# Two phases of a macaron block merged into one pass of slots, with Q recomputed from reloaded u1 and the attention output kept feature-major

**Profile.** How to read it: one execution, slowest core, us unless ns; L and a number is a source line. 1 busy time by engine, 2 the same in 40 slices (tenths; PEclk the granted TensorE clock), 3 DMA queues, 4 the chain that set the end, 5 groups by cost and what they waited for, 6 DMA issues and landing times.

```text
span 1588.7 us, 24637 instructions; the slowest of 8 cores (1565.0 to 1588.7 us)
## 1 busy us (share of the span) xinstructions
PE 1419.5 (89%) x8069; PEld 666.3 (42%) x8224; DVE 1138.3 (72%) x1810; ACT 327.7 (21%) x713; POOL 121.5 (8%) x229
## 2 busy tenths in 40 slices
PE   0456999999999999999999999959889899999998
PEld 0123444444444444444444444424444344444543
DVE  1365778778777788777788775447667688887885
ACT  2012332322333322323323323200000000000000
POOL 2000000000000000000000000010000000000000
PEclk9778999999999999999999999979999999999999
DMA  9968646554566655555645642079999999999984
GB/s 243 181 152 146 133 120 124 135 134 106 133 139 133 117 123 137 123 122 132 136 105 132 140 100 60 21 199 207 200 217 204 205 234 252 234 237 224 245 194 125
DMA packets 320477, 250.42 MB, mean 158 GB/s; under 512 B 276000, under 2 KB 276000, under 8 KB 318304
## 3 DMA queue, kind: packets, MB, share of 16 engines
q1 hardware_dynamic: 289920, 138.45, 46.9%
q0 software_dynamic: 30432, 110.38, 23.8%
HBM read 106.17 MB, written 83.89 MB: 120 GB/s over the span
## 4 chain that ended last, share of the span: by engine, by line
PE 78%; DMA 12%; DVE 5%; issue 3%; ACT 1%; SPq 1%; DVEq 0%; ACTq 0%
PE pR L428 38%; PE pF L428 23%; PE pR L475 13%; DMA u2fm<-u 6%; DMA u0fm<-u 4%; PE pR L504 1%; PE pK L458 1%; DVE kvz L301 1%; DMA wo<-wfT 1%; DVE st L261 1%; DMA attnfm<-attn 1%; DMA xt<-x 1%; PE pK L507 1%; DVE st L262 1%; DVE y L288 1%
## 5 line engine op out<-in xcount | busy, mean ns | idle before, releaser
L428 PE MATMUL pF<-sw,u0fm 128*128 128x512 bf16 x993 | 243.3, 395 | 92.4 <-DMA u0fm<-u 90.6
L428 PE MATMUL pR<-sw,u2fm 128*128 128x512 bf16 x998 | 238.3, 390 | 28.7 <-DMA u2fm<-u 24.1
L428 PE MATMUL pF<-wo,attnfm 128*128 128x512 bf16 x990 | 230.5, 381 | 11.1 <-DMA attnfm<-attn 7.6
L428 PE MATMUL pR<-wv,u1fm 128*128 128x512 bf16 x1023 | 231.2, 379 | 6.5 <-DVE phiQ L314 6.4
L428 PE MATMUL pR<-wk,u1fm 128*128 128x512 bf16 x997 | 230.0, 379 | 1.5
L475 PE MATMUL pR<-u1fm,wq 128*128 128x512 bf16 x988 | 224.5, 379 | 7.3 <-issue 5.8
L371 ACT ACTIVATE ln<-mv,epsc 128x1 f32<-128x1 f32 x192 | 56.6, 295 | 708.2 <-DVE mv L365 499.6
L428 PEld LDWEIGHTS pF<-sw,u0fm 128*128 128x128 bf16 x1024 | 103.0, 101 | 222.8 <-issue 111.4
L428 PEld LDWEIGHTS pR<-sw,u2fm 128*128 128x128 bf16 x1024 | 101.6, 100 | 157.8 <-issue 45.7
L428 PEld LDWEIGHTS pR<-wv,u1fm 128*128 128x128 bf16 x1024 | 100.0, 98 | 127.9 <-issue 7.8
L428 PEld LDWEIGHTS pR<-wk,u1fm 128*128 128x128 bf16 x1024 | 100.2, 98 | 120.8
(11 more groups left out here) (59 smaller groups left out, 1113.2 us busy)
## 6 DMA issues: line engine op xcount, KB each, us to landing
xt<-x SPq DMA_DIRECT2D x64, 512.0 KB, 5.4
y1scr<-y POOLq DMA_DIRECT2D x64, 512.0 KB, 5.9
xt<-y1scr POOLq DMA_DIRECT2D x64, 512.0 KB, 5.5
out<-y SPq DMA_DIRECT2D x64, 512.0 KB, 4.9
qscr<-phiQ POOLq DMA_DIRECT2D x64, 256.0 KB, 6.5
phiQ<-qscr POOLq DMA_DIRECT2D x16, 1024.0 KB, 7.8
wo<-wfT SPq DMA_DIRECT2D x8, 512.0 KB, 9.6
wq<-wqT POOLq DMA_DIRECT2D x1, 2048.0 KB, 19.1
```

What stands on the lines that cost most here:

```text
L428: mm = e.matmul(dst, lhs(c), w_sb[:, c, h * 512:(h + 1) * 512], start=(c == 0), stop=(c == 7))
```

**Timings so far.**

- time, median of 3 runs: 1602.35 us (1591.33 to 1608.75)
- span of the profiled execution, its slowest core: 1588.7 us (cores: 1565.0 to 1588.7)
- PE (matmul) busy: 1419.5 us, 89% of the span
- DVE busy: 1138.3 us, 72%
- ACT busy: 327.7 us, 21%
- moved by DMA: 250.42 MB, mean 158 GB/s

**Computes.**

```python
def _layernorm(x, axis=-1, eps=1e-5):
    m = jnp.mean(x, axis=axis, keepdims=True)
    v = jnp.var(x, axis=axis, keepdims=True)
    return (x - m) / jnp.sqrt(v + eps)

# x: (32, 2048, 1024) f32, all weights (1024, 1024); 16 heads of 64; phi(x) = elu(x) + 1
def ffn(x, weight):
    return jnp.einsum('bsi,oi->bso', x, jnp.sign(weight))

def attn(x, Wq, bq, Wk, bk, Wv, bv, Wo, bo):
    Q = phi(heads(x @ Wq.T + bq)); K = phi(heads(x @ Wk.T + bk)); V = heads(x @ Wv.T + bv)
    KV = jnp.einsum('bhnd,bhne->bhde', K, V)
    out = jnp.einsum('bhnd,bhde->bhne', Q, KV)
    norm = jnp.einsum('bhnd,bhd->bhn', Q, K.sum(axis=2))[..., None] + 1e-6
    return merge_heads(out / norm) @ Wo.T + bo

x = x + 0.5 * ffn(_layernorm(x), ffn_weight)
x = x + attn(_layernorm(x), ...)
x = x + 0.5 * ffn(_layernorm(x), ffn_weight)
```

**Modification.** All work of a tile is done in one loop of slots. In slot i a core does the first feed-forward of tile i+3, the K and V projections of tile i, the K-times-V sum of tile i-1, a quarter of the Q projection (256 features for 512 tokens) for group (i-15)//4, a quarter of the attention product of the group a slot later, the output projection of tile i-20 and the second feed-forward of tile i-22. phi(Q) is no longer stored: the feature-major u1 is stored and loaded again. The attention product is computed feature-major: two 512-column matmuls give numerator and denominator, ScalarE inverts the denominator by Ln and Exp, and one DMA transpose per tile falls away. The K-times-V product is done over pairs of heads (8 matmuls of 128 columns, and 8 of one column for the sum of K). PSUM is now three pairs of banks, each used two to three times in a slot, and two banks for K times V. The order in which the weights are loaded is new; `wqo` first holds the eight f32 chunks of the feed-forward weight. In the cut diff below the removed lines of the loops are left out, since the kernel above shows them.

```diff
-NG = NT // 4
-NH = 16
 HD = 64
 LN_EPS = 1e-5
 ATT_EPS = 1e-6
-NX = 6
-LS = 7
-LA = 6
-LF = 5
+NX = 4
+NY = 5
+NU = 4
+LF = 3
+LX = LF + 2
+LQ = NJ - 1
+LN = LQ + 1
+LA = LN + 4
+LO = LA + 2
...
+    u1scr = nc.dram_tensor("u1scr", [NT, P, D], BF16, kind="Internal").ap()
...
+        pA = es.enter_context(nc.psum_tensor("pA", [P, 2, 512], F32))
+        pB = es.enter_context(nc.psum_tensor("pB", [P, 2, 512], F32))
+        pC = es.enter_context(nc.psum_tensor("pC", [P, 2, 512], F32))
+        pKV = es.enter_context(nc.psum_tensor("pKV", [P, 8, P], F32))
+        pZ = pC[:, 0, 0:8]
...
+        SLOTS = range(-LX, NT + LO + 1)
...
             load_x(0)
...
+            load_wf(0)
+            load_wf(1)
             load_x(1)
+            for c in range(2, 6):
+                load_wf(c)
+            load_x(2)
+            load_wf(6)
+            load_wf(7)
+            load_x(3)
...
+                if NX <= a + 1 < NT:
+                    e.wait_ge(vU1, a + 2 - NX)
+                    e.wait_ge(dY1o[(a + 1) % NX], 16 * ((a + 1) // NX))
+                    load_x(a + 1)
...
+            e.wait_ge(sSw, 5)
             e.dma_start(out=wk[:, :, :], in_=wkT.rearrange("(c p) d -> p c d", p=P)).then_inc(gWk, 16)
+            e.dma_start(out=bk1[:, :], in_=bk[0:1, :].broadcast_to([P, D])).then_inc(gBk, 16)
             e.dma_start(out=wv[:, :, :], in_=wvT.rearrange("(c p) d -> p c d", p=P)).then_inc(gWv, 16)
+            e.wait_ge(sSw, 8)
             for i in SLOTS:
...
                 f = i + LF
                 if 0 <= f < NT:
...
+                    e.wait_ge(vY1, f + 1)
+                    e.dma_start(out=y1scr[f], in_=xt[:, f % NX, :]).then_inc(dY1o[f % NX], 16)
+                    e.wait_ge(dU1T[f % NU], 16 * (f // NU + 1))
+                    e.dma_start(out=u1scr[f], in_=u1fm[:, f % NU, :, :].rearrange("p c n -> p (c n)")).then_inc(
+                        dU1o[f % NU], 16)
+                if 3 <= i < 11:
+                    c = i - 3
+                    e.dma_start(out=wq[:, c, :], in_=wqT[c * P:(c + 1) * P, :]).then_inc(gWq, 16)
+                    e.dma_start(out=wo[:, c, :], in_=woT[c * P:(c + 1) * P, :]).then_inc(gWo, 16)
+                r = i - LQ + 4
+                if 0 <= r < NT:
+                    if r >= 8:
+                        e.wait_ge(tQ, 8 * (r // 4 - 1))
+                    e.wait_ge(dU1o[r % NU], 16 * (r // NU + 1))
+                    e.dma_start(out=u1q[:, (r // 4) % 2, r % 4, :, :].rearrange("p c n -> p (c n)"),
+                                in_=u1scr[r]).then_inc(dQi[r % 8], 16)
+                t = i - LA + 1
+                if 0 <= t < NT:
+                    if t >= NY:
+                        e.wait_ge(dOut[t % NY], 16 * (t // NY))
+                    e.wait_ge(dY1o[t % NX], 16 * (t // NX + 1))
+                    e.dma_start(out=yt[:, t % NY, :], in_=y1scr[t]).then_inc(dY1i[t % NY], 16)
...
         vn = [0]
...
             ins.then_inc(vC, 1)
...
         def _(v):
...
             for i in SLOTS:
...
+                o = i - 1 - LO
+                if 0 <= o < NT:
+                    v.wait_ge(tF2, o + 1)
+                    v.scalar_tensor_tensor(yt[:, o % NY, :], flat(pC), 0.5, yt[:, o % NY, :],
+                                           ALU.mult, ALU.add).then_inc(vY3, 1)
+                f = i + LF
+                if 0 <= f < NT:
+                    v.wait_ge(tF, f + 1)
+                    v.scalar_tensor_tensor(xt[:, f % NX, :], flat(pA), 0.5, xt[:, f % NX, :],
+                                           ALU.mult, ALU.add).then_inc(vY1, 1)
+                z = i - 1
+                if 0 <= z < NT:
+                    v.wait_ge(tKV, z + 1)
+                    if z % NJ == 0:
+                        v.tensor_copy(zacc[:, :], pZ).then_inc(vZ, 1)
+                    else:
+                        v.tensor_tensor(zacc[:, :], pZ, zacc[:, :], ALU.add).then_inc(vZ, 1)
+                    v.wait_ge(vZ, z + 1)
+                    if z % NJ == NJ - 1:
+                        s = z // NJ
+                        if s == 0:
+                            v.wait_ge(gMem, 6)
+                            v.wait_ge(gBias, 64)
+                        if s >= 1:
+                            v.wait_ge(tN, 2 * NJ * s)
+                        vsync(v, v.tensor_tensor(bz[:, :, :], bvb[:, :, :],
+                                                 zacc[:, :].unsqueeze(2).broadcast_to([P, 8, HD]), ALU.mult))
+                        for r in (0, HD):
+                            v.tensor_tensor(kvz[r:r + HD, :, r:r + HD], pKV[r:r + HD, :, r:r + HD],
+                                            bz[r:r + HD, :, :], ALU.add)
+                        v.tensor_copy(zrep[0:HD, :, 0:HD], zacc[0:HD, :].unsqueeze(2).broadcast_to([HD, 8, HD]))
+                        v.tensor_copy(zrep[HD:P, :, HD:P],
+                                      zacc[HD:P, :].unsqueeze(2).broadcast_to([HD, 8, HD])).then_inc(vKvz, 1)
+                if 0 <= f < NT:
+                    v.wait_ge(vY1, f + 1)
+                    bn_two(v, 1, xt[:, f % NX, :])
+                    if f >= 2:
+                        v.wait_ge(sR2, f - 1)
+                    aggr(v, 1, mv2[:, f % 2, :]).then_inc(vMv2, 1)
+                if 0 <= i < NT:
+                    if i == 0:
+                        v.wait_ge(gBk, 16)
+                        v.tensor_scalar(bk1[:, :], bk1[:, :], 1.0, None, ALU.add).then_inc(vBk, 1)
+                        v.wait_ge(vBk, 1)
+                    for h in range(2):
+                        v.wait_ge(tK, 2 * i + h + 1)
+                        v.tensor_tensor(kb[:, h * 512:(h + 1) * 512], pB[:, h, :],
+                                        bk1[:, h * 512:(h + 1) * 512], ALU.add).then_inc(vKb, 1)
+                if 0 <= f < NT:
+                    v.wait_ge(sR2, f + 1)
+                    if f >= 2:
+                        v.wait_ge(dU1T[(f - 2) % NU], 16 * ((f - 2) // NU + 1))
+                    v.tensor_scalar(u1[:, f % 2, :], xt[:, f % NX, :], mv2[:, f % 2, 0:1], rs2[:, f % 2, :],
+                                    ALU.subtract, ALU.mult).then_inc(vU1, 1)
+                if 0 <= i < NT:
+                    v.wait_ge(sEK, i + 1)
+                    vsync(v, v.tensor_scalar(ek[:, :], ek[:, :], 1.0, None, ALU.min))
+                    v.tensor_tensor(ek[:, :], ek[:, :], kb[:, :], ALU.max).then_inc(vPhiK, 1)
+                t = i - LA
+                if 0 <= t < NT:
+                    v.wait_ge(dY1i[t % NY], 16 * (t // NY + 1))
+                    v.tensor_tensor(yt[:, t % NY, :], yt[:, t % NY, :], bob[:, :], ALU.add).then_inc(vYb, 1)
+                n = i - LN
+                if 0 <= n < NT:
+                    if n >= 8:
+                        v.wait_ge(tA, 4 * (n // 4 - 1))
+                    v.wait_ge(sRd, 2 * n + 1)
+                    v.tensor_tensor(attnfm[:, (n // 4) % 2, 2 * (n % 4), :], pB[:, 1, :], rd[:, 0, :],
+                                    ALU.mult).then_inc(vAt, 1)
+                q = i - LQ
+                if 0 <= q < NT:
+                    if q == 0:
+                        vsync(v, v.tensor_scalar(bq1[:, :], bqs[:, :], 1.0, None, ALU.add))
+                    if q >= 2:
+                        v.wait_ge(tN, 2 * (q - 1))
+                    for k in range(2):
+                        c = 2 * (q % 4) + k
+                        v.wait_ge(sEQ, 2 * q + k + 1)
+                        vsync(v, v.tensor_scalar(eq[:, k, :], eq[:, k, :], 1.0, None, ALU.min))
+                        v.scalar_tensor_tensor(phiQ[:, (2 * q + k) % 4, :], pA[:, k, :], bq1[:, c:c + 1],
+                                               eq[:, k, :], ALU.add, ALU.max).then_inc(vQ, 1)
+                if 0 <= n < NT:
+                    v.wait_ge(sRd, 2 * n + 2)
+                    v.tensor_tensor(attnfm[:, (n // 4) % 2, 2 * (n % 4) + 1, :], pC[:, 1, :], rd[:, 1, :],
+                                    ALU.mult).then_inc(vAt, 1)
+                if 0 <= t < NT:
+                    v.wait_ge(tA, t + 1)
+                    v.wait_ge(vYb, t + 1)
+                    v.tensor_tensor(yt[:, t % NY, :], flat(pB), yt[:, t % NY, :], ALU.add).then_inc(vY2, 1)
+                    v.wait_ge(vY2, t + 1)
+                    bn_two(v, 2, yt[:, t % NY, :])
+                    if t >= 2:
+                        v.wait_ge(sR3, t - 1)
+                    aggr(v, 2, mv3[:, t % 2, :]).then_inc(vMv3, 1)
+                a = i + LX
                 if 0 <= a < NT:
                     v.wait_ge(dX[a % NX], 16 * (a // NX + 1))
...
+                    bn_two(v, 0, xt[:, a % NX, :])
+                    if a >= 2:
+                        v.wait_ge(sR1, a - 1)
+                    aggr(v, 0, mv1[:, a % 2, :]).then_inc(vMv1, 1)
+                if 0 <= t < NT:
+                    v.wait_ge(sR3, t + 1)
+                    if t >= 1:
+                        v.wait_ge(dU2T[(t - 1) % 2], 16 * ((t - 1) // 2 + 1))
```

(214 more changed lines are left out.)

349 lines of the change are left out of this document (72 added, 277 removed).

**Outcome.** Change in run time: +1.1%.

The kernel after takes 1614.54 us (median of 20 runs, lowest 1607.32) against 1599.39 us of the kernel before (20 runs): a ratio of 1.0108 with a 95% interval of 1.0081 to 1.0135, so about 1% slower. The ratio is that of the runs in which no group of cores ran at a lower granted clock than the rest; that is why it is not the quotient of the two medians. The profiled execution spans 1609.4 us on its slowest core. PE is busy 1461.3 us (91%), DVE 1113.9 us (69%), ACT 490.4 us (30%); DMA moves 233.61 MB.

What follows compares the result with a forecast made beforehand. The prediction took TensorE to set the pace before and after: 1420 - 17 (done before the first V) + 80 + 13 + 45 + 20 + 8 = 1569 us, a few more from span to timed median: 1573 us, range 1532 to 1615 us.

Steps and rivals of the forecast that it cites:

- The change in matmul work: TensorE over 64 tiles: 1420 us instead of 1440 us, a merged slot about 22.2 us against 22.5 us.
- The first V matmul: Start of the kernel: the first V matmul begins at 80 us instead of 119 us.
- The hand-over in the full slot: Full slots: K-times-V waits for Y3, as VectorE needs about 7.6 us against PE's 6.8; 1.1 us a slot, 45 us.
- building kvz: The four kvz builds: they may cost 8 us.
- The late weights: Late loads of wq and wo: they may cost 20 us.
- The partly filled slots: Slots 15 to 19 and 60 to 79: the forecast sum has no term for waits there.
- the tail: End of the kernel: 13 us added to the sum.
- The way to a slower time: Fixed VectorE and ScalarE orders, three PSUM pairs: 2.5 us a slot, not 1.1; 1630 us. Slower by over 1%: chance 0.18.

**Why the prediction was wrong.**

The forecast was 1573 us, 1.8% below the 1602 us then known, within 1532 to 1615; the kernel takes 1614.5 us, 1.1% more than the kernel before: at the upper end of the range, and in the other direction than forecast. The trace and the runs allow a ledger of what every step was worth.

**The change in matmul work: wrong, by 43 us, but not what moved the sum.** The forecast solved two window averages for the price of a matmul and came to 1440 us of work before and 1420 after, a small saving. But the averages held waits, and a few records are missing from the trace. The undisturbed repeats say otherwise. A slot of the first phase took 14.29 us and a tile of the second 7.55 us; the timeline of the kernel before has both:

```profile
551.67 3.62 PE L428 MATMUL pR<-wv,u1fm 128*128 128x512 bf16 x16
565.96 3.62 PE L428 MATMUL pR<-wv,u1fm 128*128 128x512 bf16 x16
...
1282.92 3.61 PE L428 MATMUL pF<-wo,attnfm 128*128 128x512 bf16 x15
1290.48 3.61 PE L428 MATMUL pF<-wo,attnfm 128*128 128x512 bf16 x16
```

Together that is 21.84 us a tile, 1398 us in all. The merged slot has 6 x 3.45 us of projections, 0.86 us for the four matmuls of the attention product and 0.64 us for K times V: 22.2 us, 1421 us in all. So the change adds 23 us of PE work where a saving of 20 was foreseen: 0.36 us a tile. Beyond their projections the two repeats of the kernel before hold 0.49 us for K times V and 0.65 us for the attention product; now these take 0.64 and 0.86 us. The price of the merged kernel, 1420 us, was right, and only this one entered the sum; the error lies in the work of the kernel before, against which the gain was judged. The Trainium skill, "TensorE: Matmul & The Clock Gate" (section "Wait — 56ns, not 53.3ns?"), gives 215.7 ns from start to start for 512 columns at 2.4 GHz; the trace agrees, with 3.45 us for 16, or 215.6 ns. That this work is paid for is shown for the full slots: with the denominator matmuls done twice a full slot grew from 23.22 to 23.66 us.

**The first V matmul: right.** It was put at 80 us and came at 81.1 us instead of 119, a gain.

**The hand-over in the full slot: right in mechanism, 12 us too dear.** The sum of K goes into pC, which the second feed-forward uses too. The forecast saw that the K-times-V matmuls therefore wait for Y3, the VectorE operation that adds the second feed-forward to the residual and so empties pC, behind two sets of statistics and two normalisations, and gave it 1.1 us a slot and 45 us in all, plus 8 us for building kvz (the K-times-V matrix with the bias in it, once a sequence). Measured are 23.22 us against 22.2 us of work, and 41 us over the slots from 20 to 60 with the kvz builds in it. When VectorE emptied pC before the second normalisation, and nothing else was changed, the slot fell to 22.27 us and the kernel to 1579.1 us, 35.5 us less.

**The late weights: right.** 20 us were given to the loads of wq and wo during the first slots. The 15 slots lost 19 us on the profiled core. Without the loads they took 165.4 us for 165 us of work and the kernel 1592.7 us, 21.8 us less.

**The partly filled slots: left out of the sum, and this is the failed step.** The sum was 1420 us of matmul work, 17 of it done before the first V, and 80, 13, 45, 20 and 8 us for the start, the tail, the full slots, the late weights and kvz. It has no term for waits in the slots 15 to 19 and 60 to 79, and gives no reason for that; they cost 52 us. In these slots some stages run and others do not, and the stages that are missing are those that hid VectorE's chains. Against the matmul work of each stretch, the kernel after loses there:

| stretch, us | which slots | work | lost | what PE waits for |
|---|---|---|---|---|
| 265 to 355 | 15 to 19: Q, no output projection yet | 75.8 | 15 | phi(Q), which empties pA (10.0), then half clock |
| 1277 to 1375 | 60 to 64: no first feed-forward, last kvz | 76 | 22 | Y3, which empties pC (10.9), zrep (4.0), half clock behind both |
| 1375 to 1562 | 64 to 79: no K and V | 172 | 15 | first attention quarter (7.3), Y3 (2.3), then half clock |

(Work is counted as above, 3.45 us for each projection. zrep is the sum of K, spread out for the denominator matmuls; half clock is the lower level of TensorE's clock, 1.2 GHz.) The waits of the second line in the view of the kernel after:

```profile
PE pKV L481 <- DVE yt L259: 10.9, 4, 2.7
PE pB L513 <- DVE zrep L287: 4.0, 1, 4.0
```

These 52 us, less the 12 us by which the full slots with the kvz builds came out cheaper than foreseen (41 for 53), are the 40 us between the sum of 1569 us and the profiled span of 1609.4 us. When the first feed-forward and the K projection exchanged their PSUM pairs in slots 16 to 20, on top of the earlier Y3, the first line fell by 12 us and the kernel by 10.7 us.

**The sum of both.** All of this is one profiled core of each kernel; on the seven others of the kernel after the slots 20 to 60 take 921.7 to 921.9 us as well. In the kernel before, PE lost about 92 us ahead of its first V matmul (119 us less 27.6 us of work done by then), 30 us in the first phase after that (1036 - 119.2 us for 914.6 - 27.6 us of work), and 69 us from the end of the first phase at 1036 us (552.7 us for 64 x 7.55 us). The kernel after loses 64, 19, 41, 52 and 13 us: before the first V, in the first 15 slots, in the full slots, in the partly filled ones, in the tail. That is 189 us against 191 us. **The main cause of the outcome is this: the change did remove about 96 us of waits (28 at the start, 11 in what was the first phase, 57 at the junction and in the second phase), and gave 93 us back, mostly in hand-overs between VectorE and PE through three PSUM pairs and the half clock behind them, 41 us in full slots and 52 us in partly filled ones, while the matmul work rose by 23 us.** The numbers that show it for 46 of the 93 us: with the order of one VectorE operation changed the kernel took 1579.1 us, and with the exchange of two PSUM pairs in five slots besides 1568.4 us, 46 us below the kernel after and 1.6% below the kernel before. The 22 us around the last full slot and the 15 us after it are read from the trace alone; no run took them away.

The way to a slower time that the forecast named, 2.5 us a full slot instead of 1.1, did not come about.

**What to carry to other kernels.**

Take the price of a matmul stage from an undisturbed repeat in the timeline, never from the average of a window. When stages are interleaved in one loop, write down what the fixed order of each engine does in every kind of slot, the partly filled ones at the ramps too: some 25 of them lost more here (52 us) than the 40 full ones (41 us). In an engine's order, put the operation that empties a shared PSUM bank as early as its input is ready, and work that has a whole slot to spare (here u0) behind it. Look at what ties two stages together: here it is eight columns, the sum of K, in a pair that another stage fills. That other places for them would free the slot was not tried.

**What the runs showed of the hardware.**

A short wait can cost twice, and whether it does is not settled by its length alone. In the slots 15 to 19 of the kernel after PE waits for phi(Q), by the same program on all eight cores. After the wait of 2.0 us the granted clock fell to its lower level (1.2 GHz) on six of the eight cores, and the next 16 matmuls took 5.30 us; on the other two they took 3.61 us. After the three waits of 1.81 us it fell on none. The wait of 2.55 us was followed by the lower level in the kernel after on the profiled core, and not on the profiled core of the run without the late weights. Of the waits of 2.7 us for Y3 in the slots 61 to 63, the first two were followed by it on the profiled core and the third was not. After the 0.8 to 1.2 us of every full slot the clock stayed at 1.00. The window 1356 to 1375 us of the kernel after, with its wait for zrep, shows the level:

```profile
1356.00:1375.00 19.00, 12.30 (x56) 0.73 0.27 84
```

The 16 Q matmuls behind that wait took 6.19 us. The Trainium skill, "TensorE: Matmul & The Clock Gate" (section "What's actually happening") says that the clock is binary, 1.2 or 2.4 GHz; the 0.73 is thus a mean of the two levels, and the durations of 16 matmuls in this trace, from 3.62 to 6.55 us, are no evidence against it: in the group from 274.64 us, which took 5.30 us, the level changes on the way, and the mean clock from 275 to 280 us is 0.67.

DMA need not be full on average to hold PE up: its share was 0.79 in the first 15 slots, and still u0fm, which has two buffers, came late eight times there; without the 16 weight loads PE did not wait for it in these slots, and a transpose of u0 landed after 3.4 us instead of 6.2 (medians between 100 and 230 us).
